# A new order for the first steps of a GroupNorm and linear-attention kernel

### Which function is being tuned?

```python
x = x + L0(_gn(x), w_qkv, w_proj, gamma, beta, bn_mean, bn_var)

def L0(x, ...):                       # x: B, C, N with N = 4096
    q, k, v = split(einsum('oc,bcn->bon', w_qkv, x))      # each b, n, c
    q, k = relu(q), relu(k)
    v = concatenate([v, ones])
    kv = einsum('bnc,bnv->bcv', k, v)
    out = einsum('bnc,bcv->bnv', q, kv)
    out = out[..., :-1] / (out[..., -1:] + EPS)
    y = einsum('oc,bcn->bon', w_proj, out)
    scale = gamma / sqrt(bn_var + BN_EPS)
    return (y - bn_mean) * scale + beta
```

### Which lines change?

The keys' third of the QKV weights loads first, then the eight chunks of the first image, then the projection weights and the other two thirds, then the eight chunks of the second image; before, all QKV weights came first, eleven chunks behind them, and one chunk more per step. The high half of x is computed by ScalarE from the loaded x with a scale and a shift (`gshift`, a new step of the group statistics), no longer from `xn`. The first chunk is normalised and split in two halves. The queries' weights are scaled in step 1, `vectors` runs in step 4 and the scales of the attention in step 5. The statistics of the second image's first four chunks are taken ahead of step 0 and the other four in steps 0 to 3. ScalarE adds the bias to x from step 10 on, two chunks per step until it has caught up.

```diff
+    EARLY = 2 * NCH
+    BIASES = NCH + 2
...
+        gshift = sb("gshift", [P, 2, H])
...
+        def split_count(g, i=1):
+            return 1 + i if g == 0 else g + 2
...
-                sp.wait_ge(s_xlo, g + 1)
+                sp.wait_ge(s_xlo, split_count(g))
...
-            sp.dma_start(w3[:, :, :], wqkv_d).then_inc(s_w3, 16)
-            for g in range(LEAD):
+            def part(j):
+                return slice(j * C, (j + 1) * C)
+
+            sp.dma_start(w3[:, :, part(1)], wqkv_d[:, :, part(1)]).then_inc(s_wk, 16)
+            for g in range(NCH):
+                load(g)
+            sp.dma_start(wp[:, :, :], wproj_d).then_inc(s_wp, 16)
+            sp.dma_start(w3[:, :, part(2)], wqkv_d[:, :, part(2)]).then_inc(s_wv, 16)
+            sp.dma_start(w3[:, :, part(0)], wqkv_d[:, :, part(0)]).then_inc(s_wq, 16)
+            for g in range(NCH, EARLY):
                 load(g)
             turn_x(0)
...
-                if s + LEAD < NC:
+                if EARLY <= s + LEAD < NC:
                     load(s + LEAD)
...
-            pool.wait_ge(s_rrm, 1)
-            nc.gpsimd.partition_all_reduce(rall[:, :], rrm[:, :], P, bass.bass_isa.ReduceOp.max
-                                           ).then_inc(s_rall, 1)
-
-            def normalise(g):
+            def normalise(g, at=slice(0, CH)):
                 b = g // NCH
                 pool.wait_ge(s_norm, b + 1)
                 if g:
-                    pool.wait_ge(s_xlo, g)
-                for h in range(H):
-                    nc.gpsimd.tensor_scalar(xn[:, h, :], xs[:, g % XR, h, :], gneg[:, b % 2, h:h + 1],
+                    pool.wait_ge(s_xlo, split_count(g - 1))
+                for h in range(H):
+                    nc.gpsimd.tensor_scalar(xn[:, h, at], xs[:, g % XR, h, at], gneg[:, b % 2, h:h + 1],
                                             grstd[:, b % 2, h:h + 1], ALU.add, ALU.mult).then_inc(s_xn, 1)
 
-            def split_lo(g):
-                pool.wait_ge(s_xhi, g + 1)
-                nc.gpsimd.tensor_tensor(xsp[:, g % SR, 1], xn[:, :, :], xsp[:, g % SR, 0], ALU.subtract
-                                        ).then_inc(s_xlo, 1)
-
-            for g in range(NC):
+            def split_lo(g, i=1, at=slice(0, CH)):
+                pool.wait_ge(s_xn, H * split_count(g, i))
+                pool.wait_ge(s_xhi, split_count(g, i))
+                nc.gpsimd.tensor_tensor(xsp[:, g % SR, 1, :, at], xn[:, :, at], xsp[:, g % SR, 0, :, at],
+                                        ALU.subtract).then_inc(s_xlo, 1)
+
+            def largest_product():
+                pool.wait_ge(s_rrm, 1)
+                nc.gpsimd.partition_all_reduce(rall[:, :], rrm[:, :], P, bass.bass_isa.ReduceOp.max
+                                               ).then_inc(s_rall, 1)
+
+            for i in range(2):
+                half = slice(i * CH // 2, (i + 1) * CH // 2)
+                normalise(0, half)
+                split_lo(0, i, half)
+            for g in range(1, NC):
                 normalise(g)
                 split_lo(g)
+                if g == 3:
+                    largest_product()
...
-            act.dma_start(wp[:, :, :], wproj_d).then_inc(s_wp, 16)
...
-            for n, dst in enumerate((wkh, wpt)):
-                act.wait_ge(s_wt, n + 1)
-                A.copy(dst[:, :, :], ps_two(4 + n)).then_inc(s_wthi, 1)
+            act.wait_ge(s_wt, 1)
+            A.copy(wkh[:, :, :], ps_two(4)).then_inc(s_wthi, 1)
             act.wait_ge(s_bnv, 1)
             A.activation(bs[:, 1, :], bs[:, 0, :], ACT.Sqrt).then_inc(s_bnsqrt, 1)
+            act.wait_ge(s_wt, 2)
+            A.copy(wpt[:, :, :], ps_two(5)).then_inc(s_wthi, 1)
...
-            def split_hi(g):
-                act.wait_ge(s_xn, H * (g + 1))
+            def split_hi(g, i=1, at=slice(0, CH)):
+                b = g // NCH
+                act.wait_ge(s_norm, b + 1)
                 if g >= SR:
                     act.wait_ge(s_q, 2 * (g - SR + 1))
-                A.copy(xsp[:, g % SR, 0], xn[:, :, :]).then_inc(s_xhi, 1)
+                for h in range(H):
+                    last = A.activation(xsp[:, g % SR, 0, h, at], xs[:, g % XR, h, at], ACT.Identity,
+                                        bias=gshift[:, b % 2, h:h + 1], scale=grstd[:, b % 2, h:h + 1])
+                last.then_inc(s_xhi, 1)
...
             def add_bias(g):
+                act.wait_ge(s_xlo, split_count(g))
+                act.wait_ge(s_xhi, split_count(g))
                 for h in range(H):
                     A.activation(xs[:, g % XR, h, :], xs[:, g % XR, h, :], ACT.Identity,
                                  bias=obias[:, h:h + 1], scale=1.0).then_inc(s_xb, 1)
...
-            split_hi(0)
+            for i in range(2):
+                split_hi(0, i, slice(i * CH // 2, (i + 1) * CH // 2))
...
-                    if i == 1 and 0 <= s - 2 < NC:
-                        if s == 2:
+                    if i == 1 and BIASES <= s < NC + 2:
+                        if s == BIASES:
                             act.wait_ge(s_consts, 1)
-                        add_bias(s - 2)
+                        for g in range(2 * (s - BIASES), min(2 * (s - BIASES) + 2, NC)) if s < BIASES + NCH else (s - 2,):
+                            add_bias(g)
...
-            def weights_scale():
-
-                def largest():
-                    dve.wait_ge(s_w3, 16)
-                    for h in range(H):
-                        V.tensor_reduce(rmax[:, :, h], w3[:, h, 0:2 * C].rearrange("p (j i) -> p j i", j=2),
-                                        AX, ALU.max, apply_absolute_value=True).then_inc(s_wmax, 1)
-
-                def floored():
-                    dve.wait_ge(s_wmax, H)
-                    V.tensor_scalar_max(rmax[:, :, :], rmax[:, :, :], TINY).then_inc(s_wmax, 1)
-
-                def inverted():
-                    dve.wait_ge(s_wmax, H + 1)
-                    V.reciprocal(rinv[:, :, :], rmax[:, :, :]).then_inc(s_wmax, 1)
-                    V.tensor_tensor(rr[:, :], rmax[:, 0, :], rmax[:, 1, :], ALU.mult).then_inc(s_wmax, 1)
-
-                def scaled():
-                    dve.wait_ge(s_wmax, H + 3)
-                    for j, dst in ((1, wnk), (0, wnq)):
-                        for h in range(H):
-                            V.tensor_scalar(dst[:, h, :], w3[:, h, j * C:(j + 1) * C], rinv[:, j, h:h + 1],
-                                            None, ALU.mult).then_inc(s_wabs, 1)
-                    V.tensor_reduce(rrm[:, :], rr[:, :], AX, ALU.max).then_inc(s_rrm, 1)
-
-                return largest, floored, inverted, scaled
+            def keys_scale():
+                dve.wait_ge(s_wk, 16)
+                V.tensor_reduce(rmax[:, 1, :], w3[:, :, C:2 * C], AX, ALU.max, apply_absolute_value=True
+                                ).then_inc(s_wmax, 1)
+                dve.wait_ge(s_wmax, 1)
+                V.tensor_scalar_max(rmax[:, 1, :], rmax[:, 1, :], TINY).then_inc(s_wmax, 1)
+                dve.wait_ge(s_wmax, 2)
+                V.reciprocal(rinv[:, 1, :], rmax[:, 1, :]).then_inc(s_wmax, 1)
+                dve.wait_ge(s_wmax, 3)
+                for h in range(H):
+                    V.tensor_scalar(wnk[:, h, :], w3[:, h, C:2 * C], rinv[:, 1, h:h + 1], None, ALU.mult
+                                    ).then_inc(s_wabs, 1)
+
+            def queries_scale():
+                dve.wait_ge(s_wq, 16)
+                V.tensor_reduce(rmax[:, 0, :], w3[:, :, 0:C], AX, ALU.max, apply_absolute_value=True
+                                ).then_inc(s_qmax, 1)
+                dve.wait_ge(s_qmax, 1)
+                V.tensor_scalar_max(rmax[:, 0, :], rmax[:, 0, :], TINY).then_inc(s_qmax, 1)
+                dve.wait_ge(s_qmax, 2)
+                V.reciprocal(rinv[:, 0, :], rmax[:, 0, :]).then_inc(s_qmax, 1)
+                V.tensor_tensor(rr[:, :], rmax[:, 0, :], rmax[:, 1, :], ALU.mult).then_inc(s_qmax, 1)
+                dve.wait_ge(s_qmax, 4)
+                V.tensor_reduce(rrm[:, :], rr[:, :], AX, ALU.max).then_inc(s_rrm, 1)
+                for h in range(H):
+                    V.tensor_scalar(wnq[:, h, :], w3[:, h, 0:C], rinv[:, 0, h:h + 1], None, ALU.mult
+                                    ).then_inc(s_wabs, 1)
...
+
+            def attention_scales():
                 dve.wait_ge(s_rall, 1)
...
-            STAT_STEPS = 17
+            STAT_STEPS = 18
...
+                    step(V.tensor_tensor(gshift[:, b % 2, :], gneg[:, b % 2, :], grstd[:, b % 2, :], ALU.mult))
                     assert done[0] == STAT_STEPS
                     dve.sem_inc(s_norm, 1)
...
-            between = list(weights_scale())
-            between.pop(0)()
+            keys_scale()
             for g in range(NCH):
                 channel_stats(g)
-                if between:
-                    between.pop(0)()
-                if g == NCH // 2:
+                if g == 1:
+                    keys_weights()
+                if g == 3:
```

(28 more changed lines are left out.)

### What does the profiler show before the change?

One profiled execution on the slowest core, in us unless ns is written; L12 is line 12 of the kernel. 1 busy time (PEld: TensorE's weight loads), 2 busy tenths in 40 slices (PEclk: granted clock), 3 DMA queues, 4 the chain that ended last, 5 costly groups with the idle time before them and its releaser, 6 DMA issues.

```text
span 1426.5 us, 29279 instructions
## 1 busy us (share of the span) xinstructions
PE 1379.2 (97%) x10964; PEld 1071.4 (75%) x10964; DVE 992.4 (70%) x2242; ACT 886.3 (62%) x2278; POOL 473.2 (33%) x391
## 2 busy tenths in 40 slices
PE   3889999999999999999999999999999999999997
PEld 2678777777777777777777777777777777777764
DVE  5557867677686776867667686776868677675565
ACT  2456666656666665666666666666666666666663
POOL 2553333324333333334334333333333333343100
PEclk8999999999999999999999999999999999999999
DMA  6788998989999898998989889898989989787587
GB/s 206 148 175 181 212 202 197 213 197 210 195 203 215 192 225 191 208 210 192 213 192 222 201 190 215 189 222 199 202 211 200 214 189 222 178 168 158 136 175 177
DMA packets 637165, 279.80 MB, mean 196 GB/s; under 512 B 570976, under 2 KB 571232, under 8 KB 637024
## 3 DMA queue, kind: packets, MB, share of 16 engines
q1 hardware_dynamic: 635664, 277.66, 87.7%
q10 hardware_dynamic: 1360, 0.27, 0.1%
HBM read 68.16 MB, written 67.11 MB: 95 GB/s over the span
## 4 chain that ended last, share of the span: by engine, by line
PE 85%; DMA 1%; ACT 1%; DVE 1%; issue 0%; ACTq 0%
PE ps L692 7%; PE ps L675 7%; PE ps L676 7%; PE ps L677 7%; PE ps L694 7%; PE ps L693 7%; PE ps L657 7%; PE ps L659 7%; PE ps L658 7%; PE ps L638 7%; PE ps L639 7%; PE ps L640 7%; DMA late<-late 1%; PE ps L707 0%; PE ps L708 0%; PE ps L709 0%
## 5 line engine op out<-in xcount | busy, mean ns | idle before, releaser
L280 POOL TENSOR_TENSOR xsp<-xn,xsp 128x1024 f16<-128x1024 f32 x128 | 272.0, 2125 | 719.4 <-ACT xsp L308 719.4
L333 ACT ACTIVATE late<-ps,rden 128x256 f16<-128x256 f32 x512 | 214.5, 470 | 258.0 <-DVE rden L522 258.0
L514 DVE SCALAR_TENSOR_TENSOR klo<-ps,khi 128x512 f16<-128x512 f32 x256 | 177.1, 692 | 245.0 <-ACT khi L314 244.7
L638 PE MATMUL ps<-wkh,xsp 128*128 128x256 f16 x1024 | 280.9, 274 | 11.2 <-POOL xsp L280 11.2
L657 PE MATMUL ps<-xt,khi 128*128 128x258 f16 x1024 | 280.2, 274 | 9.8 <-DVE klo L514 6.0
L659 PE MATMUL ps<-xt,klo 128*128 128x258 f16 x1024 | 280.9, 274 | 0.0
L640 PE MATMUL ps<-wkh,xsp 128*128 128x256 f16 x1024 | 280.9, 274 | 0.0
L639 PE MATMUL ps<-wkl,xsp 128*128 128x256 f16 x1024 | 280.9, 274 | 0.0
L675 PE MATMUL ps<-by,xsp 128*128 128x256 f16 x1024 | 278.8, 272 | 0.9 <-DVE late L528 0.9
L677 PE MATMUL ps<-by,xsp 128*128 128x256 f16 x1024 | 279.1, 273 | 0.0
L676 PE MATMUL ps<-by,xsp 128*128 128x256 f16 x1024 | 279.0, 272 | 0.0
(11 more groups left out here) (95 smaller groups left out, 1771.6 us busy)
## 6 DMA issues: line engine op xcount, KB each, us to landing
xs<-in_x SPq DMA_DIRECT2D x128, 512.0 KB, 4.5
out<-xs SPq DMA_DIRECT2D x128, 512.0 KB, 3.2
xt<-xsp SPq DMA_TRANSPOSE x128, 4.8
late<-late SPq DMA_TRANSPOSE x128, 4.5
late<-in_L_conv_w_qkv SPq DMA_DIRECT2D x1, 768.0 KB, 5.4
late<-in_L_conv_w_proj ACTq DMA_DIRECT2D x1, 256.0 KB, 5.6
by<-bx SPq DMA_TRANSPOSE x16, 4.8
bn<-in_L_conv_bn_gamma ACTq DMA_DIRECT2D x1, 1.0 KB, 7.6
```

The source lines that it names most:

```text
L638: T.matmul(k_out, x_hi[:, h, at], wkh[:, h, :], start=(h == 0), stop=False)
```

### How fast was the old version?

| | before |
|---|---|
| time, median of 3 | 1427.61 us |
| profiled execution | 1428.27 us, span 1426.5 us |
| busy: PE, DVE, ACT, POOL | 97%, 70%, 62%, 33% |
| PE busy in 20 to 30 us | 0.00 us |
| PE busy in 36 to 40 us, 40 to 46 us | 1.62 us, 3.91 us |
| PE busy in 70 to 90 us | 17.05 of 20 us |
| PE busy in 110 to 150 us | 40.00 of 40 us |
| PE busy in 1380 to 1426 us | 37.26 of 46 us |
| x loads, transposes of x: us from issue to landing, median | 4.5, 4.8 |

### Did it help?

Slower: a run takes 2.2% more time than it did.

The changed kernel takes 1458.7 us, the median of 4 runs (1457.34 to 1461.88), against 1427.45 us for the kernel before in the same session (1426.4 to 1429.79). The ratio is 1.0219, with a 95% interval of 1.0207 to 1.0231: some 31 us slower. The span of the profiled execution grew from 1426.5 to 1460.1 us.

The account below looks back on a forecast made before the run. The prediction took TensorE to bound the kernel. Its terms, -6.5 - 1 + 2.5, were given as -5 to -6.5 us, for a forecast of 1421.5 us, range 1416.5 to 1425.5.

Parts of the forecast that it names:

- a change to the beginning can only move the moment from which it runs without gaps: TensorE hardly ever stands still from 110 us on, so the beginning only shifts its gapless start, before at 42.09 us.
- The statistics' aggregation: At the start, fewer weights ahead of the chunks and no query scaling: aggregation starts near 17.5 instead of 20.93 us.
- The first sums: First block of sums on TensorE: expected near 32.5 us, where before it began at 34.64 us.
- the first chunk was complete: Transposed first chunk at the start: expected ready near 25.5 us, after some 2.7 us gained on normalise, cast and subtraction.
- the loads issued ahead: 9 MB of loads issued ahead of the first transposed chunk: at 311 GB/s they last until about 29 us.
- The second sums: Second block of sums on TensorE: expected near 35.5 us without the klo wait, 6.5 us earlier than 42.09.
- 6.5 won: Gain at the beginning: second sums 6.5 us earlier than 42.09 us.
- 1 more: Term of -1 us; steps 0 to 4 have no loads, which may save part of 2.4 us of transpose waits.
- 2.5 lost: Cost of +2.5 us: about 2 us of klo waits, perhaps 0.5 us for doubled bias additions on ScalarE.
- The bias additions and the moved vectors: Doubled ScalarE bias additions perhaps 0.5 us; vectors in step 4 and queries in step 1 about 2 us of klo waits.
- waits for the low halves of the keys: TensorE's klo waits, from vectors in step 4 and queries in step 1: about 2 us.

### Why was the prediction wrong?

The forecast was a gain of 6 us, and the kernel lost 31 us. The beginning came out nearly as forecast; two costs in the change were not in the sum.

- **The main cause, in numbers.** With GpSimd's all-reduce replaced by a plain copy (which leaves out the maximum over the partitions) and the high half of x cast from `xn` again, the changed kernel took 1429.08 us instead of 1458.7, level with before (ratio 1.0008, 0.9999 to 1.0017). Taken back one at a time they gave 12.7 and 15.8 us. The loss is these two parts, and they add.
- **"a change to the beginning can only move the moment from which it runs without gaps"** ("it" is TensorE). This is the step that failed most. The high half is computed for every chunk, not only at the beginning, and the prediction put the new way of computing it at nothing for all chunks but the first. Put alone into the kernel before, the computation from the loaded x took it from 1428.19 to 1449.17 us. TensorE's waits for bx, the values that an image's sums are turned into before the next image's sums may begin, rose from 1.4 to 20.6 us. The new high half takes two instructions of ScalarE and 1.52 us where the cast took 1.05. At each image's end a chain goes from ScalarE's high half over GpSimd's low half and a small product of VectorE (`ksr`) to bx. Before the change that chain ended just in time: the next sums began 0.06 us after VectorE was done. In the changed kernel it ends 1.6 us later, counted from the last sums, TensorE waits about 1.5 us, and an image takes 86.83 us instead of 85.21.
- **How the chain is tied.** The product `ksr`, of 128x2, ended within 0.03 us of GpSimd's subtraction at fourteen of the sixteen image ends, in the kernel before and in the changed one. At the other two it began with no subtraction under way, and took 0.14 us. Moved behind the low half of bx, it let TensorE's next sums go earlier, and the changed kernel fell to 1447.05 us. The Trainium skill, page "SBUF — State Buffer", section "SBUF: two separate sides", says that a VectorE instruction with two SBUF inputs and a GpSimd instruction that reads SBUF lock each other out for their whole length; the ends at 611.95 and 611.93 us agree.
- **The all-reduce was not in the sum at all.** Its move from the idle beginning into the middle of the work was in the diff, and the trace lists it with 0.38 us. In the kernel before it stood at 14.39 us, and GpSimd waited until 25.14 us anyway, so its cost could not be seen. In its new place GpSimd stood still for 5.60 us ahead of it and 7.31 us behind it; TensorE waited 11.3 us, and worked at half clock (0.50) afterwards. Without it the kernel took 1445.96 us. One more all-reduce at the start did not make the later one cheaper (5.95 and 7.06 us of stillness, 1456.54 us). The Trainium skill, page "GPSIMD Engine Reference", section "Instruction dispatch", says that the first call of a freshly loaded GpSimd kernel pays some 6 us more for loading its code, with no instruction in the profile to show it. The 5.60 us ahead of the all-reduce are near that, though no run shows that they are such a load; the time behind it, and the full cost on the second use, are what these runs show.
- **What was right, and what was luck.** The statistics' aggregation was forecast near 17.5 us and came at 17.65. The first sums were forecast near 32.5 us and came at 32.03, but by two errors that cancel: the first chunk was complete at 26.69 us and not near 25.5, and its transposes took 5.3 us from there and not 7. The next two took 4.2 and 4.3 us, and the first three of the kernel before 4.2 to 6.0, so the loads issued ahead can't have held it back by much more than 1 us. The second sums were forecast near 35.5 and came at 36.06, 6.0 us earlier than before. The forecast's own terms (6.5 won, 1 more, 2.5 lost) add up to 5.0 us, and it took 6.1.
- **The bias additions and the moved vectors were priced at 2.5 us together.** With the two main losses taken back, the kernel was 8.1 us ahead at the second image's first sums, with 1.1 us of waits for the low halves of the keys since the first sums (the forecast had about 2), and 0.3 us behind at the fifteenth image's. The waits that took the lead are for bx: one of 2.4 us, when ScalarE adds two biases a step, with a fall of the clock behind it, and then 0.3 us at each of the image ends that follow. For these last a likely source is the step for `gshift`, which this kernel still computes on VectorE for every image: the next instruction there begins 0.51 us after the step ahead of it instead of 0.32. Neither cause was tried alone.

### What carries over to other kernels?

A TensorE that never waits tells nothing of how near the others are to making it wait: before an instruction that runs once per chunk is made 0.5 us longer, follow the chain from it to the next wait that TensorE could have, at the places where buffers change hands, and not only the busy shares. A part that is moved out of idle time has to be priced in its new place, and the idle time around it in the old place says how much of its cost may have been out of sight. Parts of a change that act at different places are worth trying apart: here the earlier beginning worked where it acted, and two other parts turned it into a loss.

### What did the runs show of the hardware?

- GpSimd's all-reduce of 128x1, listed with 0.38 us, had 5.6 to 6.1 us of stillness ahead of it and 7.1 to 7.3 us behind it in the four traces in which it ran between ordinary operations of GpSimd, in one of them as the second in the program.
- A VectorE product of two 128x2 tiles took 2.00 us beside GpSimd's subtraction of 2.12 us, and 0.14 us where no subtraction was under way when it began. Wherever it began beside one, in the kernel before and in the changed one, it ended with it.
- Two ScalarE instructions of 128x512 from float32 with a scale and a bias took 1.52 us together, one cast of 128x1024 took 1.05 us.
